# Layer 1's sum, normalisation and q, k, v, r products of rows 0 to 1023 moved into steps of the recurrence

## The diff under test

Chunk p of 256 rows (p = 0 to 3) is finished by the recurrence at step 256 (p + 1). In 44 steps from step 256 (p + 1) + 104 on, one piece per step: the addition of the LSTM's output to x (4 steps, VectorE), the normalisation (12), the k, v and r products of two row blocks (20, a matmul pair per step and an eviction every fourth step), the q products (8). Their weights come through the same two buffers. Results and weights lie in room that the recurrence no longer reads. Behind the loop, the sum, the normalisation and the products are left for rows 1024 to 1279; the eight finished blocks of r are stored in the table during that normalisation. In the edge stage 52 attention groups are woven into the tiles instead of 76, and ScalarE and VectorE apply elu + 1 to the finished k and q there.

```diff
...
+        xp = sb("l_xp", [P, 2, M16, W], scope=att)
+        tail = TailRoom(flat(w1), wo_w2[:, :], late[:, :], agg[:, :],
+                        xp[:, :, :, :].rearrange("p a m n -> p a (m n)"))
         rows_and_lstm(g, d, x, xn, agg, wo_w2[:, :], w1, columns, late,
-                      edge[:, :, :].rearrange("p t f -> p (t f)"), pos_i[:, :].bitcast(F32), scale, h_scale)
+                      edge[:, :, :].rearrange("p t f -> p (t f)"), pos_i[:, :].bitcast(F32), scale, h_scale, xp, tail)
+        g.end_phase()
+        layer_1(g, d, x, xn, lo_t, dst_t, tile_node, r_table, tail)
         att.close()
         g.end_phase()
-        layer_1(g, d, x, xn, lo_t, dst_t, tile_node, r_table, chosen_0, chosen_1, out)
+        layer_2(g, d, x, xn, chosen_0, chosen_1, out)
...
+TADD, TLN, TKV, TQ, TAIL = 0, 4, 16, 36, 44
+DONE = W * (CHUNKS - 1)
+ROWS = DONE // P
+REST = RT - ROWS
+
+class TailRoom:
+    def __init__(self, w1, wo_w2, late, agg, xp):
+        self.b1, self.bq = w1[:, 512:768], w1[:, 768:768 + KC]
+        self.r = w1[:, 1024:1024 + ROWS * 256].rearrange("p (r c) -> p r c", r=ROWS)
+        self.bk, self.bv = w1[:, 3072:3584], w1[:, 3584:4096]
+        self.q = wo_w2.rearrange("p (k n) -> p k n", k=KC)
+        self.k, self.v = [late[:, i * ROWS * C:(i + 1) * ROWS * C].rearrange("p (r c) -> p r c", r=ROWS)
+                          for i in range(2)]
+        self.kv_flat = late
+        self.wq, self.c_w1, self.c_w2 = agg[:, 1024:3072], agg[:, 3072:4096], agg[:, 4096:5120]
+        self.wk, self.wv = xp[:, 1, 0:KC * C], xp[:, 1, KC * C:2 * KC * C]
+        self.free, self.free_2, self.free_3 = xp[:, 0, :], agg[:, 0:1024], w1[:, 0:512]
+
+def on_pe_tail(i):
+    return i >= TKV or i - TLN in (0, 1, 3, 4)
+
+def on_act_tail(i):
+    return i - TLN in (2, 3) or i >= TQ and i % 2 == 1
+
+def on_dve_tail(i):
+    return i < TLN or i - TLN in (1, 2, *range(4, 12)) or TKV <= i < TQ and (i - TKV) % 4 == 3
...
+            def tail_pieces(p):
+                a = up_to_tail(on_pe_tail, p, TKV - 1)
+                for n, (name, wide, at) in enumerate((("a_Wk", C, 0), ("a_Wk", C, 256), ("a_Wv", C, 0), ("a_Wv", C, 256),
+                                                      ("c_W1", 256, 0))):
+                    for k in range(KC):
+                        bring(k % 2, d[name][:, k * wide + at:k * wide + at + 256])
+                        used[k % 2] = (tail_pe, a + KC * n + k + 1)
+                for m in range(KC):
+                    for i in range(2):
+                        sp.wait_ge(*used[i])
+                        src = d["a_Wq"].rearrange("p (k n) -> p k n", k=KC)[:, 2 * i:2 * i + 2, m * P:(m + 1) * P]
+                        sp.dma_start(piece[:, i, :, :], src).then_inc(piece_in[i], 16)
+                        used[i] = (tail_pe, up_to_tail(on_pe_tail, p, TQ + 2 * m + i))
...
+                if c == CHUNKS - 1:
+                    for to, name in ((tail.wq, "a_Wq"), (tail.c_w1, "c_W1"), (tail.c_w2, "c_W2")):
+                        sp.dma_start(to, d[name]).then_inc(early_in, 16)
+                if c >= 2:
+                    tail_pieces(c - 2)
+            sp.wait_ge(s_input, DONE)
+            for to, name in ((tail.wk, "a_Wk"), (tail.wv, "a_Wv")):
+                sp.dma_start(to, d[name]).then_inc(early_in, 16)
+            tail_pieces(CHUNKS - 2)
...
+            def tail_steps(p, end):
+                a = (p + 1) * W + STEPS
+                cs = slice(p * W, (p + 1) * W)
+                def sums(j):
+                    if j < 2:
+                        tail_waits_dve(pe, p, TADD + 2 * j + 1)
+                        src, bank = x[:, :, cs], stat[:, 0:W]
+                    else:
+                        tail_waits_act(pe, p, TLN + j - 1)
+                        if j == 3:
+                            tail_waits_dve(pe, p, TLN + j - 1)
+                        src, bank = x2, stat[:, W:2 * W]
+                    for k in ((0, 1), (2, 3))[j % 3]:
+                        mm = pe.matmul(bank, g.mean[:, :], src[:, k, :], start=k == 0, stop=k == KC - 1)
+                    mm.then_inc(tail_pe, 1)
+                wait_act(pe, min(p + 2, CHUNKS - 1), STEPS - 1)
+                plain(a, a + TLN)
+                steps_with_sums(a + TLN, TKV - TLN, sums)
+                with pe.Fori(0, 5, 1) as u:
+                    for k in range(KC):
+                        step(u * KC + (a + TKV + k), k % 2, busy=True)
+                        if k == 0:
+                            pe.wait_ge(tail_dve, u + up_to_tail(on_dve_tail, p, TKV - 1))
+                        pe.wait_ge(piece_in[k % 2], u * 32 + 16 * (tail_loads(p) + k // 2 + 1))
+                        for b in range(2):
+                            mm = pe.matmul(row_bank[b][:, 0:256], h[:, k, p * W + b * P:p * W + (b + 1) * P],
+                                           piece[:, k % 2, :, :].rearrange("p k n -> p (k n)"), start=k == 0,
+                                           stop=k == KC - 1)
+                        mm.then_inc(tail_pe, 1)
+                tail_waits_dve(pe, p, TQ - 1)
+                with pe.Fori(0, KC, 1) as m:
+                    for i in range(2):
+                        step(m * 2 + (a + TQ + i), i, busy=True)
+                        if i == 0:
+                            pe.wait_ge(tail_act, m + up_to_tail(on_act_tail, p, TQ - 1))
+                        pe.wait_ge(piece_in[i], m * 16 + 16 * (tail_loads(p) + 5 * KC // 2 + 1))
+                        for k in (2 * i, 2 * i + 1):
+                            mm = pe.matmul(row_bank[0][:, 0:W], piece[:, i, k % 2, :], h[:, k, cs], start=k == 0,
+                                           stop=k == KC - 1)
+                        mm.then_inc(tail_pe, 1)
+                plain(a + TAIL, end)
...
+                if c == 1:
+                    plain(a + STEPS, a + W)
+                else:
+                    tail_steps(c - 2, a + W)
+            plain(a + W, a + W + STEPS)
+            tail_steps(CHUNKS - 2, N)
...
+            def tail_step(p, i):
+                cs = slice(p * W, (p + 1) * W)
+                if i < TKV:
+                    two = slice(2 * (i - TLN) - 4, 2 * (i - TLN) - 2)
+                    tail_waits_dve(act, p, i - 1)
+                    act.activation(x2[:, two, :], h[:, two, cs], ACT.Square).then_inc(tail_act, 1)
+                else:
+                    m = (i - TQ) // 2
+                    tail_waits_pe(act, p, i)
+                    if p == 0 and m == 0:
+                        act.wait_ge(bias_in, 16 * 4)
+                    act.activation(tail.q[:, m, cs], row_bank[0][:, 0:W], ACT.Identity,
+                                   bias=tail.bq[:, m:m + 1]).then_inc(tail_act, 1)
...
+            def tail_step(p, i):
+                cs = slice(p * W, (p + 1) * W)
+                j = i - TLN
+                if i < TLN:
+                    if i == 0:
+                        dve.wait_ge(s_kept, (p + 1) * W)
+                    dve.scalar_tensor_tensor(x[:, i, cs], h[:, i, cs], h_scale[:, 1:2], x[:, i, cs], ALU.mult,
+                                             ALU.add).then_inc(tail_dve, 1)
...
+                    n = (i - TKV) // KC
+                    tail_waits_pe(dve, p, i)
+                    if p == 0 and n == 0:
+                        dve.wait_ge(bias_in, 16 * 4)
+                    half = slice(256 * (n % 2), 256 * (n % 2) + 256)
+                    for b in range(2):
+                        row = 2 * p + b
+                        if n < 4:
+                            to, bias_row = ((tail.k, tail.bk), (tail.v, tail.bv))[n // 2]
+                            ins = dve.tensor_tensor(to[:, row, half], row_bank[b][:, 0:256], bias_row[:, half], ALU.add)
+                        else:
+                            g.link(dve, dve.tensor_tensor(tail.r[:, row, :], row_bank[b][:, 0:256], tail.b1, ALU.add))
+                            ins = dve.tensor_scalar(tail.r[:, row, :], tail.r[:, row, :], 0.0, None, ALU.max)
+                    ins.then_inc(tail_dve, 1)
...
-            dve.scalar_tensor_tensor(x[:, :, 0:N], h[:, :, 0:N], h_scale[:, 1:2], x[:, :, 0:N], ALU.mult, ALU.add)
+            dve.scalar_tensor_tensor(x[:, :, DONE:N], h[:, :, DONE:N], h_scale[:, 1:2], x[:, :, DONE:N], ALU.mult,
+                                     ALU.add)
...
+        layer_norm(g, "ln1", x[:, :, rest], xn[:, :, rest], sq=by_k(tail.free[:, 0:KC * REST * P]),
+                   columns=[(0, REST * P)],
+                   loads=[(r_table[i * P:(i + 1) * P, :], tail.r[:, i, :]) for i in range(ROWS)]
+                   + [(b2[:, :], d["c_b2"]), (bo[:, :], d["a_bo"])])
...
-    Q0, K0, V0 = 0, KC * NC, KC * NC + RT
-    S0 = V0 + RT
+    K0, V0 = KC, KC + REST
+    S0 = V0 + REST
+    EARLY = KC * (NC - 1)
...
+    def q_groups():
+        return [(m, LAST_COLS) for m in range(KC)] + [(m, slice(a, a + w)) for m in range(KC) for a, w in COLS[:-1]]
...
+        for i in range(ROWS):
+            k_low_of(i)
```

(121 more changed lines are left out.)

197 lines of the change are left out of this document (131 added, 66 removed).

## What the kernel has to compute

```python
# layer 0: graph attention over 21250 edges, linear attention, feed-forward; then:
x = x + lstm(layernorm(x))          # 1250 steps one after another, hidden size 512
# layer 1
xn = layernorm(x)
h = relu(xn @ gW1 + gb1) @ gW2 + gb2
gnn = h + segment_sum(h[col], row)   # r = relu(xn @ gW1 + gb1) is what is gathered here
Q, K, V = elu(xn @ Wq.T + bq) + 1, elu(xn @ Wk.T + bk) + 1, xn @ Wv.T + bv   # 8 heads of 64
mix = (Q (K^T V)) / (Q sum(K) + 1e-6) @ Wo.T + bo
x = x + gnn + mix
# then two levels of top-2 expert mixtures (4 and 8 experts), added to x
```

## Where the time went without the edit

| | |
|---|---|
| time, median of 3 | 6320.37 us (6319.11 to 6321.32) |
| the profiled execution: its own time, its span | 6368.15 us, 6366.4 us |
| TensorE busy | 5250.3 us, 82% |
| VectorE busy | 3841.8 us, 60% |
| ScalarE busy | 1841.4 us, 29% |
| GpSimd busy | 683.8 us, 11% |
| mean granted TensorE clock | 0.968 |

### One profiled run, no edit

How to read it: one execution, slowest core, us unless ns; L and a number is a source line. 1 busy time by engine, 2 the same in 40 slices (tenths; PEclk the granted TensorE clock), 3 DMA queues, 4 the chain that set the end, 5 groups by cost and what they waited for, 6 DMA issues and landing times. The chain is left out here.

```text
span 6366.4 us, 407478 instructions
## 1 busy us (share of the span) xinstructions
PE 5250.3 (82%) x179041; PEld 3601.3 (57%) x179041; DVE 3841.8 (60%) x22387; ACT 1841.4 (29%) x8915; POOL 683.8 (11%) x716
## 2 busy tenths in 40 slices
PE   1978958799877898778997779987777777887999
PEld 1433424577666676666776667766666665554545
DVE  7228867576666776666766667666666666574111
ACT  1201048333333333333333333333333333200000
POOL 0645446000000000000000000000000000351000
PEclk8989978899999999999999999999999999998999
DMA  2135456101000000000000000100000000221110
GB/s 98 48 68 151 129 146 194 63 27 31 4 0 0 16 29 18 0 0 8 28 27 0 0 0 26 31 4 0 0 0 0 0 0 0 90 80 49 70 40 10
DMA packets 173390, 236.27 MB, mean 37 GB/s; under 512 B 90522, under 2 KB 131098, under 8 KB 169779
## 3 DMA queue, kind: packets, MB, share of 16 engines
q0 software_dynamic: 41952, 116.33, 6.6%
q1 hardware_dynamic: 131154, 116.54, 6.1%
HBM read 220.18 MB, written 12.61 MB: 37 GB/s over the span
## 5 line engine op out<-in xcount | busy, mean ns | idle before, releaser
L1675 PE MATMUL l_bank<-l_w,l_hp 128*32 128x128 f16 x160000 | 2481.2, 220 | 654.1 <-DVE l_hp L1987 626.6
L1675 PEld LDWEIGHTS l_bank<-l_w,l_hp 128*32 128x32 f16 x160000 | 2255.8, 97 | 1255.8 <-DVE l_hp L1987 1236.9
L1942 DVE STREAM_TRANSPOSE agg<-l_bank 128x128 f32<-128x128 f32 x2500 | 793.1, 317 | 989.4 <-PE l_bank L1675 883.2
L1819 ACT ACTIVATE l_th<-l_z 128x8 f32<-128x8 f32 x2500 | 502.2, 201 | 1394.1 <-DVE l_z L1948 1394.1
L1685 PE MATMUL l_spare<-l_w 128*2 128x512 f16 x12056 | 859.7, 379 | 9.6 <-issue 2.1
L1823 ACT ACTIVATE l_chain<-l_th 128x2 f32<-128x2 f32 x2500 | 516.4, 207 | 1082.2 <-DVE l_th L1965 1082.2
L1972 DVE TENSOR_TENSOR l_hp<-l_chain 128x2 f16<-128x2 f32 x2500 | 423.0, 169 | 401.2 <-ACT l_chain L1823 236.3
L2176 POOL DMA_INDIRECT ga_rows<-r_table,dst_t x176 | 168.1, 955 | 4461.1 <-DMA r_table<-c_r 4333.6
L1987 DVE TENSOR_TENSOR_SCAN l_hp<-l_chain,l_hp 128x6 f16<-128x6 f32 x2500 | 467.6, 187 | 0.3
L1948 DVE TENSOR_REDUCE l_z<-agg 128x8 f32<-128x24 f32 x2500 | 438.0, 175 | 42.6
L1965 DVE SCALAR_TENSOR_TENSOR l_th<-l_terms 128x2 f32<-128x2 f32 x2500 | 406.4, 163 | 0.0
(11 more groups left out here) (426 smaller groups left out, 4845.7 us busy)
## 6 DMA issues: line engine op xcount, KB each, us to landing
w<-in_g_W SPq DMA_DIRECT2D x128, 128.0 KB, 2.1
w<-in_l_Wx SPq DMA_DIRECT2D x128, 128.0 KB, 2.1
keys<-in_src_by_tile SPq DMA_DIRECT2D x7, 1344.0 KB
e_w<-in_e_W SPq DMA_DIRECT2D x2, 4096.0 KB
e_chosen<-chosen SPq DMA_DIRECT2D x24, 256.0 KB, 6.0
late<-in_l_Wh SPq DMA_DIRECT2D x8, 512.0 KB
late<-in_l_Wx SPq DMA_DIRECT2D x1, 4096.0 KB, 12.1
w<-in_g_Wo SPq DMA_DIRECT2D x32, 128.0 KB, 2.3
```

Source lines behind the costliest of these rows:

```text
L1675: mm = pe.matmul(banks[par][q][32 * j:32 * j + 32, 0:128], hp[:, par, k // 2, row_of(k) + 30 - 30 * v:row_of(k) + 62 - 30 * v], w16[:, hal ...
L1819: act.activation(th[:, 2 * q:2 * q + 2, 1:], z[:, q, :].rearrange("p (j m) -> p j m", m=GATES), ACT.Tanh, scale=2.0 ** -Z_BITS).then_inc(s ...
L1942: dve.transpose(turn[:, par, q, :, 1:33], banks[par][q][:, 0:128].rearrange("p (m r) -> p m r", r=32)).then_inc(s_turned[q], 1)
```

## Expected

The prediction took the recurrence's latency chain and the unoverlapped stretch behind it to matter, with TensorE as the limit in the edge tiles. Its terms 11 - 36 - 70 = -95 us gave 6225 us, range 6195 to 6262.

## On the chip

New time over old: 0.9909, so faster.

The changed kernel takes 6264.14 us (median of 4, lowest 6260.44) against 6320.84 us; the ratio is 0.9909, 95% interval 0.9896 to 0.9922: 57 us are won where 95 were forecast, and the time lies 2 us outside the range. The median holds one disturbed execution of 7175 us; the ratio leaves it out. The profiled execution took 6261.97 us, its span is 6260.2 us.

The account below looks back on a forecast made before the run.

Parts of the forecast that it names:

- Normalisation and r: Behind the loop, last input to last r row: 42 and 21 us fall to an estimated 19 and 8, -36 us.
- Edge tiles with attention: Edge stage, about 310 us: TensorE sheds 86 us of k, v and q products, 70 of them won, -70 us.
- Layer 0 and the experts: Stages outside the loop, normalisation and edge tiles; the prediction's sum holds no term for them.
- The recurrence: Loop of 1250 steps: 176 more loaded steps at about 0.06 us extra each, +11 us, perhaps 25.
- the bound of 25 us: Loop: perhaps +25 us instead of +11 if the paired evictions of the row products lie on the chain.
- the strongest rival: Loop code changes under all 1250 steps: 0.1 us more per step costs 125 us, giving 6340 us; called unlikely, slower 0.04.

## Afterwards

### Why the prediction was wrong in size and right in direction

The main cause of the outcome, in one sentence: taking four fifths of the sum, normalisation and products out of the serial stretch behind the recurrence won 100 to 102 us (957.6 or 959.6 us from the last step's input to the end, then 858.0), and the recurrence gave back 33 to 39 us of it (4150.3 or 4156.0 us, then 4189.4), because TensorE was halted in it by two badly placed waits (10.1 and 4.4 us in the steps that they stood in) and by its own new code, which came too late (some 10 us of waits for instructions).

Term by term, against the first trace of the kernel before, the forecast +11, -36, -70 and nothing for the rest became +33.4, -40.6, -62.2 and +1.2, -68 in sum; against a second trace of it the sum is -62, and the timed runs give -57.

**Normalisation and r, forecast -36 us: right.** They took 63.1 us from the last laid input and now 22.5, -40.6. The normalisation ended after 14.9 us where I had estimated 19, the last r block 7.6 us behind it (estimate 8); which part of the 19 was priced too high was not looked at.

**Edge tiles with attention, forecast -70 of TensorE's 86 us: about right.** The stage went from 308.4 to 246.2 us, -62. As foreseen, the saved matmuls did not count in full. Other engines moved towards the limit: VectorE is busy for 182 us of 247 (before 192 of 309), and GpSimd's gathers with their issue take 204. TensorE's own busy time fell by 66 us and not by 86, in part because its granted clock fell from 0.96 to 0.89: the tile matmuls alone took 8.9 us more. What took the missing 8 us of the stage was not tried.

**Layer 0 and the experts, put at nothing: right.** A second trace of the kernel before has the loop beginning at 1214.6 us, as after the change (1212.8); the first trace, at 1250.8, was off by itself. Behind the last edge tile 588 us became 589.

**The recurrence, forecast +11 us, at most 25: this step failed; it measured +33 to +39.** I took the average extra of the steps that already held a piece, 0.06 us, times the 176 new ones. The average is not how the cost arises. Of the 176 new steps 144 take under 3.35 us, and the median 3.305, like the plain ones; the spare room holds their work. The cost sits in the other 32. The kernel before could have shown it: of its 416 loaded steps 376 take under 3.35 us, and nearly all of the extra lies in the other 40.

- TensorE waited for VectorE's eviction of r *ahead* of the recurrent matmuls of the step behind it, the first that holds a q product. VectorE was then at four operations in a row (1.4 us), so TensorE stood idle for about 2.2 us, four times (9.0 us), and in two of the four cases its clock was halved behind it, where 128 matmuls took 3.57 instead of 1.97 us. With that one wait moved behind the recurrent matmuls, the four steps gave back 10.1 us, and the ratio to before went from 0.9909 to 0.9886 (0.9869 to 0.9902). For the bound of 25 us I had asked whether the evictions would lie on the chain: those of k and v do not, that of r, four operations long, does by 0.47 us per chunk, 1.9 us in all.
- A second wait, for ScalarE's last product, stood ahead of the first of the 44 new steps and made it 4.76 us in three chunks, 4.4 us in all. With it moved too, the loop came to 4164.8 us and the time to 6234.6 us, ratio 0.9876 (0.986 to 0.9893): some 78 us won by the same work.
- Without the two waits the loop is 24.6 us shorter, 14.5 of that in the steps that they stood in; the other 10 lie in steps that the edit did not touch, and can't be told from the scatter between traces. What is left over the kernel before is again 14.5 us. 1.9 of them are r's eviction; most of the rest goes with TensorE's code, whose waits for issue (waits for nothing that the profile shows) are 21.5 us against 11.0. The kernel before, with TensorE's loop only cut at the same places and no work in it, was 26 us slower (ratio 1.0042), with 34.3 us of such waits; ScalarE's and VectorE's steps written out cost nothing (0.9999); TensorE's 44 steps per chunk written out one by one instead of looped made the recurrence 105 us longer. In this order TensorE's instruction packets were 180, 132 and 320, against 132 before and 176 in the change.

I had named the loop's new code as the strongest rival, at 0.1 us per step over all 1250 steps, and thought it unlikely because the step body is the same. As a price on every step it was not paid: the plain steps still take 3.30 us. But that the body is the same text did not make it free, since each new loop is a new copy of it that must be brought in. That is paid where a copy is new, and so came to some 10 us of waits in the change and to 23 to 28 with filler in place of the work, not to 125.

The Trainium skill, "Runtime: NRT & Kernel Launch", section "Instruction fetch mechanics", describes instructions fetched in blocks of 16 KiB through the engine's own queue, mostly hidden when code runs straight on, with a stall at a taken branch to code that isn't there; it names that as a reason to unroll fully. TensorE's packets agree with the blocks (2.16 MB in 132 packets; those of the other queue are half as large, 1.24 MB in 151), and so does the free straight code of ScalarE and VectorE. For TensorE in this kernel the measurement decides otherwise: straight code came too late in nearly every step, and unrolling was by far the worst form.

How much of it lies at each border between loops can't be told: the halts moved between runs (one step early in the third stretch of new steps took 6.2 us after the change, 7.0 with one wait moved, 5.7 with both; step 1025, which holds no new work, took 6.5 us after the change and 3.6 to 3.8 before), and the two traces of before alone differ by 6 us in the loop. Why the empty borders cost more than the same borders with work in them is open.

### What to carry to other kernels

When work is put into the gaps of a latency chain, place every wait of that work behind the chain's own instructions in the same step; one wait ahead of them cost its full length here, and twice the clock fell behind it. Look also at the longest run of side work on each engine of the chain: two operations of VectorE fitted the gap, four did not. Price the new code apart from the new work: on TensorE, which issues some 280 instructions in 3.3 us here, first passes through new copies of a body cost time, so reuse one loop body where possible and don't unroll it; on ScalarE and VectorE written-out code was free. An average extra over loaded steps hides both; look at the steps one by one before multiplying.

### What was not expected of the hardware

- TensorE halts inside a run of matmuls with no engine to wait for, and the more so the more new code it has: 11.0 or 12.9 us in the loop before, 26.3 after, 34.3 with the empty borders alone, 91.7 with the new steps written out. The loop grew by 0.73 us for each further packet of about 16 KB when all of it is new straight code, and by 0.5 to 0.6 when it is new loop bodies (48 packets, 22.8 to 28.5 us).
- Halts of 2.26 to 2.32 us of TensorE between matmuls were followed by 3.4 us at a granted clock of 0.5 (1.2 instead of 2.4 GHz) in three places of the loop after the change (3399.0, 4651.7 and 5115.9 us), while two other halts of about the same length, ahead of the first q products of the first and the third chunk, were not. The halt ahead of 4651.7 us was one for instructions, the other two were waits for VectorE.
